# Expert rows scattered once to a two-row table and added at the end; two output projections moved into attention steps 37 and 45

## The diff under test

Each expert row is stored, without an addition, into a table `y_dram` that has one row for a token's first expert and one for its second (and 512 rows for empty slots). The stores need no order among themselves; a buffer of `ytok` is reused once its own store has landed. After the last store, SyncE loads the table back into SBUF (where the turned inputs were), and GpSimd adds both halves to `x_sb`, from step 59 on. The stores of x + b_out to DRAM are gone, the slots' clearing is four DMAs in place of one, and the value bias of batch 1 is added in steps 13 and 14 in place of 21. The output projections of batch 0 run in steps 37 and 45 in place of 59 and 60; the tile-free steps are 37 and 45 in place of 29 and 45. The diff, with little of the unchanged code around it:

```diff
--- before.py
+++ after.py
@@ -82,19 +82,22 @@
 DRAIN = 2
-TILE_STEPS = [s for s in range(16, 57) if s not in (29, 45)]
-TURN = {(ITERS - 2, 3): 0, (ITERS - 2, 4): 1, (ITERS - 1, 6): 2}
-PROJECT = {(ITERS - 1, 3): 0, (ITERS - 1, 4): 1, (ITERS - 1, 7): 2}
-ADD = {(ITERS - 1, 5): 0, (ITERS - 1, 6): 1}
+TILE_STEPS = [s for s in range(16, 57) if s not in (37, 45)]
+TURN = {(NHG, 3): 0, (NHG, 4): 1, (ITERS - 1, 6): 2}
+PROJECT = {(NHG, 5): 0, (NHG + 1, 5): 1, (ITERS - 1, 7): 2}
+ADD = {(NHG, 5): 0, (NHG + 1, 5): 1}
 SCATTER = {5: [(0, 0, 8), (0, 8, 9)], 6: [(0, 9, 12)], 7: [(0, 12, 15)], 8: [(0, 15, 16), (1, 0, 3)], 9: [(1, 3, 5)],
 V_GROUP = PAIRS
+BIAS_STEPS = 13, 14
 RING = 4
-X_SLOTS = ETILES
+X_SLOTS = -(-ETILES // RING) * RING
 XCOLS = D + 2
+CHUNK_STEPS = [it * GROUPS + g for it, g in PROJECT]
@@ -158,13 +161,13 @@
         xslot_dram = dram("xslot_dram", [X_SLOTS * P, XCOLS], F32)
-        sum_dram = dram("sum_dram", [TOK + P, D], F32)
+        y_dram = dram("y_dram", [TOPK * TOK + RING * P, D], F32)
         xn = xn_row[:, :, 0:D]
-        free_row = sb("free_row", [P, XCOLS])
+        free_rows = sb("free_rows", [P, RING, XCOLS])
         meta = sb("meta", [P, METAS, 2])
@@ -198,6 +201,7 @@
         xnT, xnT_back = xn_cols[:, 0, :], xn_cols[:, 1, :]
+        y_back = xn_cols.rearrange("p k (t d) -> p k t d", d=D)
@@ -272,7 +276,7 @@
         RANK_BANK, V_BANKS = 5, (5, 6)
-        PROJ_BANKS = 6, 5
+        PROJ_BANKS = 6, 6, 6, 5, 6
@@ -325,15 +329,17 @@
         y_done, y_saved = sem("y_done"), sem("y_saved")
-        ids_ready, weights_ready, sum_stored, summed = sem("ids_ready"), sem("weights_ready"), sem("sum_stored"), sem("summed")
-        sum_loaded = [sem(f"sum_loaded{i}") for i in range(NCH)]
+        ids_ready, weights_ready = sem("ids_ready"), sem("weights_ready")
+        y_stored = [sem(f"y_stored{i}") for i in range(RING)]
+        y_loaded = [sem(f"y_loaded{i}") for i in range(NCH)]
+        first_added, y_added = sem("first_added"), sem("y_added")
         out_view = out.rearrange("b (t p) d -> p (b t) d", p=P)
-        sum_view = sum_dram[0:TOK, :].rearrange("(t p) d -> p t d", p=P)
+        y_view = y_dram[0:TOPK * TOK, :].rearrange("(k t p) d -> k p t d", k=TOPK, p=P)
         ds = bass.ds
@@ -449,12 +455,9 @@
             sp.wait_ge(zeros_ready, 1)
-            sp.dma_start(xslot_dram.rearrange("(t p) d -> p t d", p=P),
-                         free_row[:].unsqueeze(1).broadcast_to([P, X_SLOTS, XCOLS])).then_inc(slots_clear, 16)
-            sp.dma_start(sum_dram[TOK:TOK + P, :], free_row[:, 0:D]).then_inc(sum_stored, 16)
-            for n in range(NCH):
-                sp.wait_ge(xb_ready, n + 1)
-                sp.dma_start(sum_view[:, CT * n:CT * (n + 1), :], x_sb[:, CT * n:CT * (n + 1), :]).then_inc(sum_stored, 16)
+            for r in range(RING):
+                sp.dma_start(xslot_dram.rearrange("(a r p) d -> r p a d", r=RING, p=P)[r],
+                             free_rows[:, r:r + 1, :].broadcast_to([P, X_SLOTS // RING, XCOLS])).then_inc(slots_clear, 16)
             for hg in range(1, NHG):
@@ -485,7 +488,8 @@
-                    sp.wait_ge(summed, 16 * (tiles[0] - METAS + GROUP))
+                    for r in range(RING):
+                        sp.wait_ge(y_stored[r], 16 * ((tiles[0] - METAS + r) // RING + 1))
                 sp.dma_start(meta[:, tiles[0] % METAS:tiles[0] % METAS + len(tiles), :],
@@ -527,11 +531,15 @@
-                    sp.wait_ge(summed, 16 * ETILES)
+                    for r in range(RING):
+                        sp.wait_ge(y_stored[r], 16 * ((ETILES - 1 - r) // RING + 1))
                     for n in range(NCH):
-                        sp.dma_start(x_sb[:, CT * n:CT * (n + 1), :], sum_view[:, CT * n:CT * (n + 1), :]).then_inc(sum_loaded[n], 16)
+                        for k in range(TOPK):
+                            sp.dma_start(y_back[:, k, CT * n:CT * (n + 1), :], y_view[k, :, CT * n:CT * (n + 1), :]).then_inc(y_loaded[n], 16)
             ends = [CT * n for n in range(NCH)] + [TILES - CT + CT * (piece + 1) // LAST_PARTS for piece in range(LAST_PARTS)]
             for n in range(len(ends) - 1):
+                if n < HALVES:
+                    sp.wait_ge(y_added, n + 1)
                 sp.wait_ge(out_ready, n + 1)
@@ -590,8 +598,8 @@
             pool.iota(xn_row[:].bitcast(I32)[:, :, D], pattern=[[P, TILES]], base=0, channel_multiplier=1).then_inc(ids_ready, 1)
-            link(pool.memset(free_row[:], 0.0))
-            pool.iota(free_row[:].bitcast(I32)[:, D:D + 1], pattern=[[0, 1]], base=TOK, channel_multiplier=1).then_inc(zeros_ready, 1)
+            link(pool.memset(free_rows[:], 0.0))
+            pool.iota(free_rows[:].bitcast(I32)[:, :, D], pattern=[[P, RING]], base=TOPK * TOK, channel_multiplier=1).then_inc(zeros_ready, 1)
@@ -625,7 +633,7 @@
-            pool.wait_ge(slots_clear, 16)
+            pool.wait_ge(slots_clear, 16 * RING)
             pool.wait_ge(slots_ready, 1)
@@ -637,22 +645,28 @@
                     pool.tensor_copy(xn_row[:, cols, D + 1], wtop[:, cols, 1]).then_inc(weights_ready, 1)
+                    pool.iota(xn_row[:].bitcast(I32)[:, cols, D], pattern=[[P, BLOCKS]], base=TOK + t0 * P, channel_multiplier=1).then_inc(ids_ready, 1)
                     pool.wait_ge(weights_ready, 2 + t0 // BLOCKS)
+                    pool.wait_ge(ids_ready, 2 + t0 // BLOCKS)
                 for t in range(t0, t1):
-            def sum_tile(m):
+            def store_tile(m):
                 pool.wait_ge(y_saved, m + 1)
-                if m == 0:
-                    pool.wait_ge(sum_stored, 16 * (NCH + 1))
-                if m >= 1:
-                    pool.wait_ge(summed, 16 * m)
-                pool.indirect_dma_start(out=sum_dram, out_offset=bass.IndirectOffsetOnAxis(ap=meta[:].bitcast(I32)[:, m % METAS, 0:1], axis=0),
-                                        in_=ytok[:, m % RING, :], in_offset=None, compute_op=ALU.add).then_inc(summed, 16)
+                pool.indirect_dma_start(out=y_dram, out_offset=bass.IndirectOffsetOnAxis(ap=meta[:].bitcast(I32)[:, m % METAS, 0:1], axis=0),
+                                        in_=ytok[:, m % RING, :], in_offset=None).then_inc(y_stored[m % RING], 16)
+            def add_tiles(n):
+                xs = x_sb[:, CT * n:CT * (n + 1), :]
+                if n < HALVES:
+                    pool.wait_ge(out_ready, n + 1)
+                pool.wait_ge(y_loaded[n], 16 * TOPK)
+                pool.tensor_tensor(xs, xs, y_back[:, 0, CT * n:CT * (n + 1), :], ALU.add).then_inc(first_added, 1)
+                pool.wait_ge(first_added, n + 1)
+                pool.tensor_tensor(xs, xs, y_back[:, 1, CT * n:CT * (n + 1), :], ALU.add).then_inc(y_added, 1)
@@ -680,21 +694,25 @@
                 if out_m is not None:
-                    sum_tile(out_m)
+                    store_tile(out_m)
                 if g == 2 and it > 0:
                     scatter(*part)
-                if (it, g) == (2, GROUPS - 3):
-                    for n in range(HALVES, NCH):
-                        add_value_bias(n)
+                if it * GROUPS + g in BIAS_STEPS:
+                    add_value_bias(HALVES + BIAS_STEPS.index(it * GROUPS + g))
                 if m is not None:
                 step(s // GROUPS, s % GROUPS)
+                if s == TILE_STEPS[-1] + DRAIN + 1:
+                    for n in range(NCH):
+                        pool.wait_ge(xb_ready, n + 1)
+                        add_tiles(n)
@@ -1111,7 +1129,7 @@
-                    dve.wait_ge(summed, 16 * (m - RING + 1))
+                    dve.wait_ge(y_stored[r], 16 * (m // RING))
                 dve.tensor_scalar(ytok[:, r, :], ps_y, meta[:, m % METAS, 1:2], None, ALU.mult).then_inc(y_saved, 1)
@@ -1125,9 +1143,12 @@
                 dve.wait_ge(proj_ready, k + 1 + piece)
-                dve.wait_ge(sum_loaded[k], 16)
+                if k < HALVES:
+                    dve.wait_ge(xb_ready, k + 1)
+                else:
+                    dve.wait_ge(y_added, k + 1)
                 xs = x_sb[:, CT * k + piece * n:CT * k + (piece + 1) * n, :]
-                dve.tensor_tensor(xs, ps[:, PROJ_BANKS[(k + piece) % 2], 0:n * D].rearrange("p (t d) -> p t d", d=D), xs,
+                dve.tensor_tensor(xs, ps[:, PROJ_BANKS[k + piece], 0:n * D].rearrange("p (t d) -> p t d", d=D), xs,
                                   ALU.add).then_inc(out_ready, 1)
@@ -1343,6 +1364,10 @@
                     pe.wait_ge(gv_saved, m)
+                for k in range(HALVES):
+                    if TILE_STEPS[m] == CHUNK_STEPS[k] + 1:
+                        pe.wait_ge(out_ready, k + 1)
                 for f in range(GV // P):
@@ -1367,17 +1392,19 @@
-                if k + piece >= 2:
-                    pe.wait_ge(out_ready, k + piece - 1)
-                if k == 0:
+                if k + piece >= 1:
+                    pe.wait_ge(out_ready, {1: 1, 2: 2, 3: 2, 4: 3}[k + piece])
+                if k < HALVES:
```

(6 more changed lines are left out.)

## The computation

```python
xn = layernorm(x)
q, k, v = split(xn @ W_qkv + b_qkv)                       # 16 heads, d_k 8
scores = q k^T / sqrt(8) + rel_bias[clip(i - j + 128, 0, 256)]
attn = softmax(scores) @ v ; attn = attn @ W_out + b_out
topv, topi = top_k(xn @ Wg.T, 2) ; w = softmax(topv)
eo[e] = (silu(xn @ W1[e].T + b1[e]) * (xn @ W2[e].T + b2[e])) @ W3[e].T + b3[e]
out = x + attn + sum over the two experts e of w_e * eo[e]
```

## Baseline

| | before |
|---|---|
| median of 3 runs | 351.5 us |
| lowest, highest run | 348.81, 352.16 us |
| profiled execution, its own time | 352.59 us |
| profiled execution, span | 350.8 us |
| mean granted TensorE clock | 0.989 |
| PE busy | 330.2 us (94%) |
| ACT busy | 297.9 us (85%) |
| DVE busy | 237.4 us (68%) |
| POOL busy | 217.7 us (62%) |
| DMA | 47.86 MB, mean 136 GB/s |
| chain that ended last | PE 68%, DVE 14%, ACT 13%, issue 4% |

### One profiled run, no edit

The page is one execution under the profiler, slowest core; times in us unless marked ns, Lnnn a source line. Parts: engine busy times, 40 slices in busy tenths (PEclk is TensorE's granted clock), DMA queues, the critical chain, the costliest instruction groups (busy, mean ns, idle before and its releaser), DMA issues.

```text
span 350.8 us, 13411 instructions
## 1 busy us (share of the span) xinstructions
PE 330.2 (94%) x5363; PEld 171.6 (49%) x5363; DVE 237.4 (68%) x655; ACT 297.9 (85%) x530; POOL 217.7 (62%) x261
## 2 busy tenths in 40 slices
PE   5898899999999999799999999999989999999995
PEld 5576424322323555465545555556546555543333
DVE  7998676687088727596289836994478738991384
ACT  1857698899999989689899999999989998998980
POOL 8436712777730677878857787787758788772000
PEclk9989999999999999899999999999999999999999
DMA  6586799741373646448455756767365745222322
GB/s 170 118 242 119 254 227 342 211 122 53 92 217 88 163 102 151 124 93 188 94 120 158 150 127 151 156 159 143 90 130 133 168 99 144 48 54 47 88 62 60
DMA packets 75930, 47.86 MB, mean 136 GB/s; under 512 B 31206, under 2 KB 70310, under 8 KB 75851
## 3 DMA queue, kind: packets, MB, share of 16 engines
q1 hardware_dynamic: 68315, 41.65, 45.1%
q0 software_dynamic: 6640, 4.69, 9.4%
q10 hardware_dynamic: 912, 0.66, 0.9%
HBM read 34.15 MB, written 13.02 MB: 134 GB/s over the span
## 4 chain that ended last, share of the span: by engine, by line
PE 68%; DVE 14%; ACT 13%; issue 4%; ACTq 0%; DVEq 0%
PE ps L1402 24%; PE ps L1324 23%; ACT probs L793 12%; PE ps L1348 10%; DVE ps L968 6%; PE ps L1361 5%; PE ps L1226 2%; DVE xn_row L856 1%; PE ps L1380 1%; DVE st L834 1%; DVE probs L913 1%; DVE gv_sb L1104 1%; ACT probs L797 1%; PE ps L1211 1%; DVE absmax L919 1%
## 5 line engine op out<-in xcount | busy, mean ns | idle before, releaser
L793 ACT ACTIVATE probs<-ps 128x512 f32<-128x512 f32 x384 | 201.2, 610 | 22.5 <-DVE ps L968 17.7
L1402 PE MATMUL ps<-q_aug,k_aug 128*32 128x512 bf16 x2048 | 160.0, 382 | 5.9 <-issue 1.4
L1324 PE MATMUL ps<-probs,v_aug 128*32 128x512 f32 x1024 | 133.0, 595 | 0.7 <-ACT probs L793 0.7
L1402 PEld LDWEIGHTS ps<-q_aug,k_aug 128*32 128x32 bf16 x2048 | 51.7, 96 | 119.4 <-ACT probs L793 79.0
L968 DVE SCALAR_TENSOR_TENSOR ps<-ps,ndelta,toep 128x256 f32<-128x256 f32 (+2 forms) x160 | 74.6, 514 | 39.5 <-PE ps L1402 38.1
L654 POOL DMA_INDIRECT sum_dram<-ytok,meta x39 | 61.9, 1588 | 31.4 <-DMA sum_dram<-ytok,meta 23.8
L968 DVE SCALAR_TENSOR_TENSOR ps<-ps,toep 128x384 f32<-128x384 f32 (+2 forms) x160 | 64.7, 452 | 22.2 <-PE ps L1402 21.7
L797 ACT ACTIVATE probs<-ps 128x1024 f32<-128x1024 f32 x64 | 63.4, 1028 | 8.2 <-PE ps L1402 8.1
L670 POOL TENSOR_TENSOR gated<-gv_sb 128x256 f32<-128x256 f32 x39 | 40.2, 1030 | 24.2 <-DVE gv_sb L1104 24.2
L642 POOL DMA_INDIRECT xslot_dram<-xn_row,slot x32 | 31.0, 970 | 22.2 <-DVE wtop L955 13.1
L1324 PEld LDWEIGHTS ps<-probs,v_aug 128*32 128x32 f32 x1024 | 31.9, 110 | 21.5 <-ACT probs L793 1.6
(11 more groups left out here) (140 smaller groups left out, 220.9 us busy)
## 6 DMA issues: line engine op xcount, KB each, us to landing
w_ring<-in_w_t SPq DMA_DIRECT2D x39, 256.0 KB
w_ring<-in_w_t SPq DMA_DIRECT2D x39, 128.0 KB, 3.4
q_aug<-parts_dram SPq DMA_DIRECT2D x144, 32.0 KB
k_aug<-parts_dram SPq DMA_DIRECT2D x48, 96.0 KB
toep<-ext_dram SPq DMA_DIRECT2D x4, 768.0 KB, 4.1
parts_dram<-room SPq DMA_DIRECT2D x8, 384.0 KB, 3.9
xslot_dram<-free_row SPq DMA_DIRECT2D x1, 2535.0 KB, 14.5
room<-xslot_dram SPq DMA_DIRECT2D x36, 64.0 KB
```

Of the source, the lines that this page charges most:

```text
L793: act.activation(p[:, j2 * CHUNK:(j2 + 1) * CHUNK], ps[:, 2 * (h % 2) + j2, :], ACT.Exp, scale=QSCALE).then_inc(probs_ready, 1)
L1324: last = mm(ps[32 * h:32 * h + VROW, PV_BANKS[c], :], v_aug[:, b * BLOCKS + j, at:at + VROW], probs[:, (g % 2) * HG + h, j2 * CHUNK:(j2 + ...
L1402: last = mm(ps[strip:strip + 32, 2 * (h % 2) + j2, :], k_aug[:, h, j * P + strip:j * P + strip + 32], q_aug[:, h, c * CHUNK:(c + 1) * CHUN ...
```

## Expected

TensorE was taken to bound the tile steps, one every 4.81 us. From 351.5 us, 5.4 us (4.3 and about 1.1 of TensorE's waits) and 0.3 us were subtracted, giving 345.8 us, range 342 to 350.

## Measured

Run time went down by 0.65%.

Over 16 runs each, the changed kernel took 347.7 us (346.64 to 349.81) and the kernel before 349.57 us (347.44 to 354.49). The ratio is 0.9935, with a 95% interval of 0.9912 to 0.9959: faster by 0.65%, about 2.3 us. The ratio is formed from the runs in the faster of the chip's two states alone; the two medians lie 1.9 us apart. The profiled executions differ by more: 345.7 us of span against 350.8.

The account below looks back on a forecast made before the run.

Parts of the forecast that it names:

- The bound by TensorE, 4.81 us a step: In the tile steps TensorE is busy nearly without a break, so GpSimd or DMAs count only where TensorE waits.
- 4.3 us lost in step 23, by the bias behind a serial wait: Second expert product: GpSimd waits 2.11 us, adds bias 3.75 us; two steps take 13.91 us, not 9.62; 4.3 us gained.
- About 1.1 us from the second wait, near 256 us: TensorE idles 1.52 us at 256.61 behind a sum that waited 1.62 us; about 1.1 us of it gained.
- All the other waits of the sums give nothing: The remaining waits of the sums on GpSimd are hidden, so removing them gains nothing.
- the sum had no term for the start: The forecast's sum was 351.5 - 5.4 (two TensorE waits) - 0.3 = 345.8 us.
- 0 to 0.5 us from moving the projections: Two steps near the end get lighter, steps 29 and 45 heavier; booked as 0 to 0.5 us gained.
- The adds on GpSimd hidden at the end: Loading back and eight GpSimd adds fall behind step 59, where GpSimd has little else; expected hidden.
- the strongest way to a slower kernel: Late adds hold up GpSimd's last normalisation and VectorE's near-diagonal adds; the end gives back 5.4 us and 2 more, about 353.5.

## Looking back

### Why the forecast direction held and the gain came out at less than half

**The main cause.** The kernel gained because GpSimd no longer comes late with the hidden rows of an expert tile. Each accumulating DMA had waited until the one before had landed, and TensorE, busy without a break in these steps, paid for it wherever GpSimd fell more than its slack behind. In two profiled executions of the kernel before, the second expert product's waits cost 4.2 and 2.7 us in step 23 and 1.6 and 3.5 us spread over other steps; in the changed kernel and in four variants of it not one of them is left. From step 0 to the end the changed kernel is 3.6 and 4.0 us shorter than those two executions. The stores are also shorter on GpSimd than the sums were, which in step 21 gave 0.5 us where the wait gave 2.0; no run parted the two for the whole kernel. What was not foreseen is what the change gives back: the first tile's rows come late, and step 16 takes 6.96 us in place of 4.56. With the clearing of the slots made one DMA, step 16 took 5.52 us. The ratio to the kernel before was then 0.9914, against 0.9935 for the change as it stands; the intervals of the two overlap (0.9882 to 0.9947, 0.9912 to 0.9959).

**The bound by TensorE, 4.81 us a step: right.** All regular tile steps of all eight traces take 4.75 to 4.93 us where nothing of the kind below holds them up.

**4.3 us lost in step 23, by the bias behind a serial wait: the place and the mechanism were right, the size was that of one execution.** With nothing but the bias moved to steps 13 and 14, step 23 took 4.85 us; with the bias left in step 21 and the stores unordered, 4.85 us as well. It took both. But 1.6 of the 4.3 us came from a stretch at half clock after the idle time (mean granted clock 0.57), and in a second execution, after an idle time of 3.00 us in place of 2.90, the clock stayed at 1.00 and the loss was 2.7 us. The Trainium skill's "TensorE: Matmul & The Clock Gate", section "What's actually happening", tells of these two levels, 1.2 and 2.4 GHz, with idleness leading to the lower; the traces agree on the levels, and show that the same idle time may or may not be followed by the lower one.

**About 1.1 us from the second wait, near 256 us: right for one execution.** Step 46 took 6.04 us in the first execution and 5.06 in the second, where the changed kernel takes 4.81: 1.2 and 0.25 us.

**"All the other waits of the sums give nothing": wrong.** Beside step 23 and the one near 256 us, the second execution lost time in steps 28 to 30, 32, 43, 44 and 48, 3.3 us in all. One trace shows one draw of waits that depend on when DMAs land. The runs fit this, without proving it: those of the kernel before spread over 7.1 us, those of the changed one over 3.2, and those of its four variants over 2.5 to 3.7. An accumulating DMA took 4.0 us from issue to landing, the plain one takes 2.7. The Trainium skill's "DMA: Bandwidth & Descriptors", section "Anatomy of one DMA — SWDGE (gpsimd) path", puts most of a DMA's fixed cost of about 2 us on the confirmation of its last write, and names HBM as the target where this is slowest. The plain store's 2.7 us, with a destination in DRAM, is somewhat above that; how the 2.7 us divides, no run shows.

**The step that failed: the sum had no term for the start.** The clearing of the slots was in the diff, as four DMAs in place of one, and the prediction does not mention it, which prices it at nothing. In the kernel before, GpSimd waited 13.1 us for VectorE's weights and not for the clearing, which landed 2 to 3 us earlier: that was its slack. The four DMAs landed 19.1 us after the first issue where the one had taken 14.5, so the scatter of the tokens started 1.9 us later after step 0, and with the numbering between its halves it ended later still. The time given back is 2.4 us, as much as the whole measured gain of 2.3 us. With one clearing DMA 1.4 of the 2.4 us came back; how the other 1.0 divides was not tried. In step 16 moving the bias has a part too: with nothing but the bias moved, step 16 took 5.77 us in place of 4.56, and with the bias left in step 21 and the rest of the change 6.62 in place of 6.96. Contention of the clearing with the loads of the bias tables was not the reason: with those held back until the clearing had landed, it took 19.1 us as well.

**0 to 0.5 us from moving the projections: nothing came of it, the lower end.** With the projections put back at the end, the steps that changed differ by 0.04 us in all.

**The adds on GpSimd hidden at the end: right.** They ran from 319.6 to 330.2 us. GpSimd's last normalisation followed at 330.1, 0.4 us long, about 2.6 us after VectorE had its input ready. That is the start of what was named as the strongest way to a slower kernel, but it held up nobody. The end behind step 63 was 0.6 us shorter than before, by the moved projections: with these put back it took its old 14.5 us.

**The time.** 345.8 us had been forecast from a median of three runs, 351.5; over 16 runs the kernel before took 349.57. The change measured 2.3 us (1.9 by the medians) where 5.7 were forecast. The 347.7 us came out within 2 us of the forecast because two errors partly cancel, which is luck: the base was 1.9 us too high, and by the medians the gain 3.8 us too large. The 0.65% fell in the band within 1%, to which a chance of 0.22 had been given, and not in the likeliest, faster by over 1%. By the two traces of before, the change is worth 3.6 and 4.0 us from step 0 to the end; both were long executions (352.59 and 353.04 us), and a typical one had less to lose. That last part is argued from the spread, not shown by a trace of a short execution.

### What to carry to other kernels

A wait that depends on DMA landings has another size in each execution: look at two profiles before booking it, and keep a stretch at half clock behind it apart from the wait itself. When a change rewrites a transfer that waits for nothing, write down the slack of what hangs on it, here 2 to 3 us, before pricing it at zero. When a stall vanishes in an experiment but the time stays, lay the steps side by side; the loss may have moved ahead of the place where it was looked for.

### What the runs showed of the hardware

About 2.6 MB of clearing took 14.5 to 15.8 us as one DMA of 520 byte rows, 19.1 to 21.2 us as four DMAs of such rows (from the first issue to the last landing), and 9.7 us as one DMA of 2,080 byte rows.

An indirect DMA with an addition held GpSimd for 1.59 us, one without for 1.00 us, and the product that follows it took 1.03 us in the first case and 0.73 in the second. From issue to landing the first took 4.0 us and the second 2.7. The rows of the kernel before, and the DMA row of the changed one:

```profile
L654 POOL DMA_INDIRECT sum_dram<-ytok,meta x39 | 61.9, 1588 | 31.4 <-DMA sum_dram<-ytok,meta 23.8
L670 POOL TENSOR_TENSOR gated<-gv_sb 128x256 f32<-128x256 f32 x39 | 40.2, 1030 | 24.2 <-DVE gv_sb L1104 24.2
...
sum_dram<-ytok,meta POOLq DMA_INDIRECT x39, 4.0
```

```profile
y_dram<-ytok,meta POOLq DMA_INDIRECT x39, 2.7
```

The DMA and the product had partly overlapped before (a DMA of 1.60 us at 125.93 us, the product at 126.97): over 39 tiles these groups lost 34.6 us of busy time (61.9 and 40.2 us, then 39.1 and 28.4), but GpSimd's busy time as a whole, with 10.2 us of new adds in it, fell by 12.5 us only.
